# Routed experts of an MXFP8 MoE layer: pairs of tiles regrouped into units of up to four, VectorE operating in PSUM

### Which function is being tuned?

```python
def mxfp8_qdq(x):          # blocks of 32 along the reduction axis
    xb = x.reshape(shp[:-1] + (shp[-1] // 32, 32))
    amax = jnp.max(jnp.abs(xb), axis=-1, keepdims=True)
    exp = jnp.floor(jnp.log2(jnp.where(amax > 0, amax, 1.0)))
    scale = jnp.exp2(jnp.clip(exp - 8.0, -127.0, 127.0))
    q = jnp.clip(xb / scale, -448.0, 448.0).astype(jnp.float8_e4m3fn)
    return (q.astype(x.dtype) * scale).reshape(shp)
...
xq, w13q, w2q = mxfp8_qdq(routed), mxfp8_qdq(w13), mxfp8_qdq(w2)
h13 = jax.lax.ragged_dot(xq, jnp.swapaxes(w13q, 1, 2), counts)
h1, h3 = h13[:, :hidden], h13[:, hidden:]
hq = mxfp8_qdq(jax.nn.silu(h1) * h3)
routed_out = jax.lax.ragged_dot(hq, jnp.swapaxes(w2q, 1, 2), counts)
...
shared = jax.nn.silu(xf @ sw1.T) * (xf @ sw3.T) @ sw2.T
return (shared + routed_sum).reshape(bs, slen, dim)
```

### What was edited?

Tiles are now worked off in 7 units of 1, 2, 2, 2, 2, 2 and 1 pairs. Gates and values go to separate PSUM banks; two units' values take two banks each. VectorE multiplies in PSUM, finds the maxima there, scales there, takes the grid from the upper 16 bits of the values as bfloat16, and adds the grid out of PSUM into SBUF. GpSimd subtracts the grid, which gives bfloat16, VectorE clips that, and GpSimd rescales it. Each step covers 128x1024 elements. The transposes of xr, the transposes of hq and the down projections share two PSUM banks. The shared expert's second projection and its addition move behind the units.

```diff
@@ -101,6 +101,7 @@
...
+        up_g, up_v, pair_a = banks("up_g", [7, 6]), banks("up_v", [0, 2]), banks("pair_a", [4, 5])
         x = sb("x_rows", [P, TT, H])
...
@@ -256,17 +257,36 @@
...
-        hq = [lb[:, 1024 + 256 * i:1280 + 256 * i].bitcast(BF16) for i in range(2)] + [wqb[:, i, :] for i in range(2)]
+        UNITS = [1] + [2] * (RT // 4 - 1) + [1]
+        NU = len(UNITS)
+        unit_pair = [sum(UNITS[:i]) for i in range(NU)]
+        assert sum(UNITS) == RT // 2
+        uf = u[:].rearrange("p c t -> p (c t)")
         lh = hT[:].rearrange("p a i c -> p (a i c)")
-        hh = [lh[:, NQ * i:NQ * (i + 1)] for i in range(2)]
-        hv = [lh[:, NQ * i:NQ * (i + 1)] for i in range(2, 4)]
-        sg = [lh[:, 4 * NQ:5 * NQ], wm[:, 0, :]]
-        hm = [lb[:, 1536 + NQ * i:1536 + NQ * (i + 1)] for i in range(2)]
-        ro = [erow[:, i, :] for i in range(2)]
-        hs = du[:, 0, 768:768 + 4 * 3 * (NQ // QBLOCK)].rearrange("p (j i n) -> p j i n", j=4, i=3)
+        def tiles_of(t, i):
+            return t[:, 0:2 * UNITS[i], :, :]
+        def wide_of(t, i):
+            return t[:, 0:UNITS[i] * NQ]
+        def values(i):
+            first = up_v.banks[i % 2]
+            return psum[:, first:first + UNITS[i], :].rearrange("p a n -> p (a n)")
+        xr = [uf[:, 512 * i:512 * (i + 1)].bitcast(BF16).rearrange("p (t h) -> p t h", h=H) for i in range(4)]
+        xrT = [lb[:, 512 * i:512 * (i + 1)].bitcast(BF16).rearrange("p (t c r) -> p t c r", c=HC, r=P) for i in range(2)]
+        hqT = [lb[:, 1024 + 512 * i:1536 + 512 * i].bitcast(BF16).rearrange("p (t c r) -> p t c r", c=HC, r=P) for i in range(2)]
+        hq = [flat2(wqb), wm[:, 1, :].bitcast(BF16)]
+        hsum = [early[:, 2 * NQ * i:2 * NQ * (i + 1)] for i in range(2)]
+        hgrid = [early[:, 4 * NQ + NQ * i:4 * NQ + NQ * (i + 1)].bitcast(BF16) for i in range(2)]
+        hlow = [early[:, 6 * NQ + NQ * i:6 * NQ + NQ * (i + 1)].bitcast(BF16) for i in range(2)]
+        sg = [lh[:, 2 * NQ * i:2 * NQ * (i + 1)] for i in range(2)]
+        ro = [delta[:, i, :] for i in range(2)]
+        hs = du[:, 1, 0:2 * 3 * (2 * NQ // QBLOCK)].rearrange("p (j i n) -> p j i n", j=2, i=3)
         w2_rows = a["L1_ffn_w2"].rearrange("(g e) (t p) d -> g p e t d", p=P, e=2)
         w13_rows = a["L1_ffn_w13"].rearrange("e (q p) d -> e p q d", p=P)
...
@@ -720,7 +738,74 @@
             pe.wait_ge(texp_ready, 1)
             experts = [nc.tensor.value_load(texp_i[0:1, t:t + 1], min_val=0, max_val=E1 - 1) for t in range(RT)]
-            pe.wait_ge(late_v.emptied, late_v.count(f"sh2{HC - 1}1"))
+            pe.wait_ge(late_a.emptied, len(late_a.turn))
+            pe.wait_ge(late_v.emptied, len(late_v.turn))
+            def rows_transposed(i):
+                pe.wait_ge(ld_rows[i % 4], 16 * (i // 4 + 1))
+                bank = pair_a.take(pe, f"xrT{i}").bitcast(BF16)
+                for t in range(2 * UNITS[i]):
+                    for c in range(HC):
+                        o = (t * HC + c) * P
+                        mm = nc.tensor.transpose(bank[:, o:o + P], xr[i % 4][:, t, c * P:(c + 1) * P], identb[:])
+                mm.then_inc(pair_a.filled, 1)
+            def up_half(i, p, out_, cols):
+                for t in range(2):
+                    e = experts[2 * (unit_pair[i] + p) + t]
+                    for c in range(HC):
+                        mm = nc.tensor.matmul(out_[:, t * HID:(t + 1) * HID], xrT[i % 2][:, 2 * p + t, c, :], w13T[:, bass.ds(e, 1), c, cols],
+                                              start=(c == 0), stop=(c == HC - 1))
+                return mm
+            def up_gates(i):
+                pe.wait_ge(pair_a.emptied, pair_a.count(f"xrT{i}"))
+                for p in range(UNITS[i]):
+                    up_half(i, p, up_g.take(pe, f"gate{i}{p}"), slice(0, HID)).then_inc(up_g.filled, 1)
+            def up_values(i):
+                up_v.take(pe, f"up{i}")
+                for p in range(UNITS[i]):
+                    mm = up_half(i, p, values(i)[:, p * NQ:(p + 1) * NQ], slice(HID, HID2))
+                mm.then_inc(up_v.filled, 1)
+            def quantized_transposed(i):
+                pe.wait_ge(hq_ready, i + 1)
+                bank = pair_a.take(pe, f"hqT{i}").bitcast(BF16)
+                for t in range(2 * UNITS[i]):
+                    for c in range(HC):
+                        o = (t * HC + c) * P
+                        mm = nc.tensor.transpose(bank[:, o:o + P], hq[i % 2][:, t * HID + c * P:t * HID + (c + 1) * P], identb[:])
+                mm.then_inc(pair_a.filled, 1)
+            def down_projection(i):
+                pe.wait_ge(pair_a.emptied, pair_a.count(f"hqT{i}"))
+                for p in range(UNITS[i]):
+                    bank = pair_a.take(pe, f"down{i}{p}")
+                    for t in range(2):
+                        e = experts[2 * (unit_pair[i] + p) + t]
+                        for c in range(HC):
+                            mm = nc.tensor.matmul(bank[:, t * H:(t + 1) * H], hqT[i % 2][:, 2 * p + t, c, :], w2T[:, bass.ds(e, 1), c, :],
+                                                  start=(c == 0), stop=(c == HC - 1))
+                    mm.then_inc(pair_a.filled, 1)
+            rows_transposed(0)
+            rows_transposed(1)
+            up_gates(0)
+            up_values(0)
+            for k in range(NU + 2):
+                if k + 1 < NU:
+                    up_gates(k + 1)
+                if k + 2 < NU:
+                    rows_transposed(k + 2)
+                if k >= 2:
+                    quantized_transposed(k - 2)
+                    down_projection(k - 2)
+                if k + 1 < NU:
+                    up_values(k + 1)
+            pe.wait_ge(up_g.emptied, len(up_g.turn))
+            pe.wait_ge(up_v.emptied, NU)
             for b in range(B):
                 bank = late_v.take(pe, f"shared{b}")
...
@@ -964,28 +999,33 @@
                 take_w(j, late_a)
...
             def take_xrT(i):
...
+                if i >= 2:
+                    act.wait_ge(up_v.filled, up_v.count(f"up{i - 2}"))
+                nc.scalar.copy(tiles_of(xrT[i % 2], i), empty(pair_a, f"xrT{i}").bitcast(BF16)[:, 0:UNITS[i] * 4 * P].rearrange(
+                    "p (t c r) -> p t c r", c=HC, r=P)).then_inc(pair_a.emptied, 1)
+            def gates(i):
+                if i >= 2:
+                    act.wait_ge(product_ready, i - 1)
+                for p in range(UNITS[i]):
+                    nc.scalar.activation(sg[i % 2][:, p * NQ:(p + 1) * NQ], empty(up_g, f"gate{i}{p}"), ACT.Silu).then_inc(up_g.emptied, 1)
             take_xrT(0)
...
+            take_xrT(1)
+            gates(0)
+            for k in range(NU + 2):
+                if k + 1 < NU:
+                    gates(k + 1)
+                if k + 2 < NU:
+                    take_xrT(k + 2)
+                if k >= 2:
+                    i = k - 2
+                    nc.scalar.copy(tiles_of(hqT[i % 2], i), empty(pair_a, f"hqT{i}").bitcast(BF16)[:, 0:UNITS[i] * 4 * P].rearrange(
+                        "p (t c r) -> p t c r", c=HC, r=P)).then_inc(pair_a.emptied, 1)
                     if i >= 2:
...
+                        act.wait_ge(st_rout[i % 2], 16 * (i // 2))
+                    for p in range(UNITS[i]):
+                        nc.scalar.copy(ro[i % 2][:, p * NQ:(p + 1) * NQ], empty(pair_a, f"down{i}{p}")).then_inc(pair_a.emptied, 1)
...
@@ -1401,47 +1441,45 @@
                 dve.wait_ge(late_a.emptied, late_a.count(f"sh0{c}{h}"))
                 v.tensor_tensor(shT[:, c, h * 512:(h + 1) * 512], src, shu[:, c, h * 512:(h + 1) * 512], ALU.mult).then_inc(late_v.emptied, 1)
+            for i in range(NU + 2):
+                new, old, older = i < NU, 1 <= i <= NU, i >= 2
+                if new:
+                    q = hs[:, i % 2, :, 0:UNITS[i] * NQ // QBLOCK]
+                if older:
+                    dve.wait_ge(hlow_ready, i - 1)
+                    r = wide_of(hlow[i % 2], i - 2)
+                    v.tensor_scalar(r, r, QMAX, -QMAX, ALU.min, ALU.max).then_inc(hclip_ready, 1)
+                if old:
+                    m = wide_of(hgrid[(i - 1) % 2], i - 1)
+                    high = values(i - 1).bitcast(U16).rearrange("p (n two) -> p n two", two=2)[:, :, 1]
+                    dve.wait_ge(scaled_ready, i)
+                    masked = mark(v.tensor_scalar(m.bitcast(U16), high, EXP_MASK_HIGH, None, ALU.bitwise_and))
+                if new:
+                    dve.wait_ge(up_v.filled, up_v.count(f"up{i}"))
+                    dve.wait_ge(up_g.emptied, up_g.count(f"gate{i}{UNITS[i] - 1}"))
+                    v.tensor_tensor(values(i), values(i), wide_of(sg[i % 2], i), ALU.mult).then_inc(product_ready, 1)
+                if old:
+                    dve.wait_ge(dstep, masked)
+                    on_grid = mark(v.tensor_scalar(m, m, QSUB, QGRID, ALU.max, ALU.mult))
+                if new:
+                    dve.wait_ge(product_ready, i + 1)
```

(74 more changed lines are left out.)

### Where does the old version spend its time?

How to read it: one execution, slowest core, us unless ns; L and a number is a source line. 1 busy time by engine, 2 the same in 40 slices (tenths; PEclk the granted TensorE clock), 3 DMA queues, 4 the chain that set the end, 5 groups by cost and what they waited for, 6 DMA issues and landing times. The chain is left out here.

```text
span 466.9 us, 4671 instructions
## 1 busy us (share of the span) xinstructions
PE 295.7 (63%) x1467; PEld 193.1 (41%) x1470; DVE 371.1 (79%) x614; ACT 173.2 (37%) x282; POOL 215.8 (46%) x161
## 2 busy tenths in 40 slices
PE   5898994166989989899987605463910934552200
PEld 3455553024578668777763202262400712321100
DVE  0917868999999878996979969989999399999022
ACT  5443266335436644752655012131210233541200
POOL 6354262743343314233233561375076257787474
PEclk9898976559999999999999865965975878875555
DMA  7991000034035615552402030200000312111244
GB/s 179 377 306 63 29 2 0 34 119 140 1 135 181 224 48 200 204 158 91 135 24 67 0 90 1 69 0 1 0 34 34 94 31 67 58 67 47 68 131 139
DMA packets 39242, 42.60 MB, mean 91 GB/s; under 512 B 4090, under 2 KB 35890, under 8 KB 39218
## 3 DMA queue, kind: packets, MB, share of 16 engines
q1 hardware_dynamic: 37170, 37.06, 24.4%
q0 software_dynamic: 2048, 5.25, 3.6%
HBM read 31.81 MB, written 10.49 MB: 91 GB/s over the span
## 5 line engine op out<-in xcount | busy, mean ns | idle before, releaser
L547 PE MATMUL psum<-early,identf 128*128 128x512 f32 x128 | 67.4, 652 | 16.2 <-DVE early L1133 16.2
L1126 DVE TENSOR_TENSOR_SCAN early<-early 128x1024 f32<-128x1024 f32 x27 | 61.6, 2283 | 0.0
L1133 DVE TENSOR_TENSOR early<-psum,early 128x1024 f32<-128x1024 f32 x32 | 38.8, 1213 | 15.1 <-PE psum L547 14.4
L628 PE MATMUL psum<-hT,ring 128*128 128x160 f32 x256 | 45.0, 301 | 2.6 <-ACT xdT L909 2.4
L615 PE MATMUL psum<-xdT,ring 128*128 128x160 f32 x256 | 44.7, 301 | 2.8 <-ACT hT L905 2.7
L615 PEld LDWEIGHTS psum<-xdT,ring 128*128 128x128 f32 x256 | 38.9, 190 | 9.7 <-issue 5.3
L538 PE MATMUL psum<-bc,sel 96*128 96x512 bf16 x64 | 26.2, 419 | 26.0 <-DVE early L1118 12.1
L1517 POOL TENSOR_TENSOR wqb<-wm,wsc 128x1024 bf16<-128x1024 bf16 x11 | 21.0, 1911 | 46.4 <-DVE wm L1110 38.3
L547 PEld LDWEIGHTS psum<-early,identf 128*128 128x128 f32 x128 | 26.5, 209 | 37.7 <-DVE early L1133 17.9
L1505 POOL TENSOR_TENSOR wv<-wv,wm 128x1024 f32<-128x1024 f32 x11 | 23.4, 2131 | 40.4 <-DVE wm L1104 37.6
L628 PEld LDWEIGHTS psum<-hT,ring 128*128 128x128 f32 x256 | 37.9, 190 | 4.6 <-ACT w13T L846 2.8
(11 more groups left out here) (260 smaller groups left out, 720.1 us busy)
## 6 DMA issues: line engine op xcount, KB each, us to landing
ring<-in_L_ffn_wi_dram SPq DMA_DIRECT2D x8, 1024.0 KB, 8.3
ring<-in_L_ffn_wo_dram SPq DMA_DIRECT2D x8, 1024.0 KB, 6.5
wraw<-in_L_ffn_w_dram SPq DMA_DIRECT2D x7, 512.0 KB, 3.6
routed_out<-erow SPq DMA_DIRECT2D x12, 256.0 KB, 2.1
early<-in_L_ffn_w_dram SPq DMA_DIRECT2D x5, 512.0 KB, 3.5
routed<-zeros SPq DMA_DIRECT2D x1, 1536.0 KB, 11.3
du<-routed SPq DMA_DIRECT2D x12, 128.0 KB, 2.4
dispatched<-zeros SPq DMA_DIRECT2D x1, 1280.0 KB, 14.4
```

The costliest lines, as they stand in the source:

```text
L547: mm = nc.tensor.matmul(ssm_y[:, c, :], identf[:], prod[s % 2][:, c, :], start=(n == 0), stop=(n == NS - 1))
L628: mm = nc.tensor.matmul(outputs.bank[:, c * CAP:(c + 1) * CAP], ring_wo[e % 2][:, k, c * P:(c + 1) * P], hT[:, e % 2, k, :], start=(k == 0 ...
L1126: v.tensor_tensor_scan(flat(hst[s % 2]), flat(dA[s % NDA]), flat(dbu[s % 2]), 0.0, ALU.mult, ALU.add).then_inc(scan_done, 1)
L1133: v.tensor_tensor(prod[s % 2], c_spread, hst[s % 2], ALU.mult).then_inc(bc_v.emptied, 1)
```

### How long did it take before?

| what | value |
|---|---|
| median of three runs | 468.6 us |
| profiled execution: its own time / its span | 468.68 us / 466.9 us |
| busy: PE / DVE / ACT / POOL | 295.7 / 371.1 / 173.2 / 215.8 us |
| stretch 370 to 397 us: DVE busy / POOL busy / granted clock | 25.13 of 27 us / 15.86 us / 0.81 |
| stretch 397 to 421 us: DVE busy / POOL busy / granted clock | 23.66 of 24 us / 19.55 us / 0.79 |
| stretch 421 to 441 us: DVE busy / POOL busy / granted clock | 10.70 of 20 us / 11.80 us / 0.54 |
| DVE product of PSUM and SBUF, 128x1024 f32 (L1118) | 1215 ns |
| DVE in the routed stage, 128x512 f32: block maxima (L1425) / scaling (L1443) / clip (L1422) | 675 / 1420 / 833 ns |

### What did the forecast say?

VectorE was taken to bound the routed stage. The units save 12 us, the wider pipeline costs 3 us and an earlier start gives 1 us: 10 us less, 458.6 us, range 453.5 to 464.5.

### Faster or slower?

Change in run time: -0.95%.

The kernel after takes 463.76 us (median of seven runs, 463.14 to 466.44) against 468.6 us before (median of seven), 4.8 us less. The ratio of the runs, which is not the quotient of the two medians, is 0.9905, 95% interval 0.9876 to 0.9934, and makes it 4.5 us. The two intervals overlap. The profiled execution took 463.14 us, the shortest of the seven, with a span of 461.4 us. Of the forecast 10 us less than half was there.

The account below looks back on a forecast made before the run.

Parts of the forecast that it names:

- The period of a full unit, 7.8 us: Routed stage: one full unit replaces two pairs and takes 7.8 us on VectorE, 2.1 us less than their 9.9 us.
- three short operations on block scales: VectorE's work in a full unit: three short operations with the gaps of their links, about 1.1 us.
- the mask: VectorE's work in a full unit: the mask was priced at 0.67 us.
- the 0.3 us allowed for the subtraction: Full unit: 7.5 us of VectorE work taken as 7.8, as GpSimd's subtraction lies between the addition and the next clip.
- the costs allowed for the end of the stage: End of the routed stage: two wide clips and rescalings one behind the other cost about 1.5 us more.
- The four passes over PSUM at 1.215 us: VectorE in a full unit: product, maxima, grid added and scaling, each at 1.215 us, 4.86 us together.
- GpSimd off the path by its busy time: Full unit: GpSimd needs 2.13 + 1.91 = 4.04 us, so it doesn't bound.
- The wider pipeline's ramp, 3 us: Ends of the routed stage: about 1.5 us waiting for the first full unit's projections, about 1.5 us at the end.
- The shared projection moved behind the units, to let them start 1 us earlier: Front of the routed stage: the 8.72 us projection leaves, but row loads issue at 366.50 us, so only about 1 us gained.
- The rival that the loop over GpSimd, TensorE and ScalarE sets the period: Routed stage: the loop from clip to next product sets 10.5 us a unit, 472 us; no own chance, slower 0.06.

Follow-up runs that it names:

- second trace: The kernel after, unchanged, run and traced again: 465.63 us, ratio 0.9936 (0.9913 to 0.9959).

### Why the direction was right and the size was not

**The main cause.** The change gained 3.0 to 4.8 us instead of 10, for the larger part because a 128x32 operation of VectorE, the one that makes the block scales, waits in every full unit for GpSimd's subtraction. It starts 0.05 us behind the subtraction and ends 0.05 us behind it, 2.12 us long. Put ahead of the addition that releases the subtraction, it takes 0.18 us, the period of a full unit falls from 9.08 to 8.08 us, and the kernel takes 460.51 us, 8.6 us below its kernel before. The size of the operation is not the reason: at 128x16 it took 0.17 us with GpSimd idle and 2.12 us beside a full subtraction, and at 128x32 it took 1.15 us beside a subtraction of half the width and 1.15 us.

The Trainium skill, "SBUF — State Buffer", section "Who interferes with whom", says that VectorE and GpSimd share a pair of SBUF ports, which a `tensor_scalar` of VectorE in a mode of two ports needs: "Whoever issues first gets the shared pair for the whole instruction; the other **fully blocks**". It says the same of a VectorE instruction with two SBUF inputs beside a GpSimd instruction that reads SBUF. The traces agree: the wait of 1.95 us (2.12 - 0.17) is that of a block to the end of the other instruction, and with the block scales put first the scaling, which has one operand in PSUM, ran beside the subtraction in 1.23 us.

**The period of a full unit, 7.8 us: the step that failed.** The forecast put three short operations on block scales, with their gaps, at 1.1 us. They measured 0.17 + 2.12 + 0.35 us. The other missed term is the mask, the operation that cuts out the exponents, out of PSUM: it was taken at 0.67 us from the same operation on SBUF and measured 1.22 us. Overlaps at the ends of instructions and the 0.3 us allowed for the subtraction give part of it back, so that 9.08 us came out. Four periods at 1.28 us too much make 5.1 us, and the small last unit held the same wait of 1.95 us. From the first product of the units to the landing of the last store, 9 us were to be saved and 3.0 us were (69.04 to 66.03 us); these two terms make 7.1 us, and about 1.3 us of the costs allowed for the end of the stage did not come. What the mask costs the kernel was not tested by itself. The Trainium skill, "VectorE: DVE Perf Modes", section "Why PSUM operands drop a tier", says that PSUM has a single read port for VectorE, so that such an operand keeps a `tensor_scalar` out of the modes that read through both SBUF ports; 1217 ns against 670 ns agrees.

**The four passes over PSUM at 1.215 us: right. GpSimd off the path by its busy time: right and misleading.** The passes took 1.21 to 1.23 us. GpSimd needed 2.12 + 1.91 us of 9.08 us. It bounded nothing by its load, but it held VectorE by the moment at which it started.

**Where the gain came from.** In the kernel before the same thing had cost more. Of its timeline, GpSimd's addition and VectorE's scaling; then its VectorE operations in the stretch of the pairs (minimum, median, maximum in ns):

```profile
412.22 1.26 POOL L1571 TENSOR_TENSOR hT<-hT,xdT 128x512 f32<-128x512 f32 x1 [0.82 <-DVE xdT L1436]
...
412.55 1.49 DVE L1443 TENSOR_TENSOR hT<-hT,du 128x512 f32<-128x512 f32 x1
```

```profile
L1443 DVE TENSOR_TENSOR hT<-hT,du x12: 691/1486/1493, 374.4 to 427.4; 128x512 f32<-128x512 f32 x12
...
L1422 DVE TENSOR_SCALAR hT<-hT x12: 419/821/1368, 375.7 to 428.9; 128x512 f32<-128x512 f32 x12
...
L1430 DVE TENSOR_SCALAR xdT<-hT x11: 419/671/672, 376.6 to 425.9; 128x512 int32<-128x512 int32 x11
```

Median less minimum is 0.80 + 0.40 + 0.25 = 1.45 us for a pair, 2.9 us for two; the unit waits 1.95 us. Less these waits, two pairs come to about 9.9 - 2.9 = 7.0 us and a unit to 9.08 - 1.95 = 7.13 us. By this reading wider passes and the work in PSUM saved hardly any work on VectorE. They took most two-input operations out of SBUF, and left one small operation in the way. This split is read from the traces and not shown by a run. Only the last 1.95 us were tested, and of them 1.00 us came back, since VectorE then waited 0.71 us for the subtraction ahead of the next clip.

**The wider pipeline's ramp, 3 us: too much.** The forecast let VectorE wait 1.5 us for the first full unit's projections and gave 1.5 us to wider operations at the end. The second product came 3.5 to 3.7 us after the first, against 2.9 us before, at most 0.8 us more, and VectorE hardly waited ahead of it: all wide products together waited 0.1 us. The last scaling ended 11.7 to 12.5 us before the last store landed, against 12.2 us before. So this term hid a part of the error in the period.

**The shared projection moved behind the units, to let them start 1 us earlier.** That did not come. Behind the issue of the row loads the first product took 6.0 to 6.3 us instead of 5.6: the first unit now waits for the transposes of a second, wider load, at a granted clock of 0.50 (1.2 GHz) instead of 1.00, since TensorE had idled where it used to compute the projection. Moved alone, in the kernel before, the projection gave 1.0 us by the ratio (0.9978, 0.9960 to 0.9997) and 0.3 us by the medians; put back in the kernel after, it changed nothing that the interval shows (464.74 us, ratio 0.9909).

**The rival that the loop over GpSimd, TensorE and ScalarE sets the period: not so here.** VectorE's product of the values with the SiLU, which would wait in that case, waited 0.1 us in all full units together. Only with the scales put first, at a period of 8.08 us, did it begin to wait for TensorE, 0.8 us in the whole stage, and one period there was 8.83 us.

**What stays open.** The two sets of runs of the same kernel gave 4.8 and 3.7 us by the medians, 4.5 and 3.0 us by ratios whose intervals overlap. In the traces the stage, from VectorE's first product of the routed rows to the end, is shorter by 2.4 and 3.9 us (132.8 and 131.4 us against 135.3 and 135.2 us). The first trace had 3.0 us more from code ahead of it: there eight convolution matmuls ran at a granted clock of 1.00 in 3.70 us, before at 0.74 in 5.40 us. That is 1.7 of the 3.0 us. In the second trace they took 6.34 us and the lead was gone. Of the seven traces two have 3.70 us there, both of a kernel with the change, and reach VectorE's first product of the routed rows at 328.62 and 329.78 us; in the other five it is 5.15 to 6.34 us, and 331.18 to 332.02 us. A part of the gain in the first profiled execution is therefore luck. Why the clock is granted in one execution and not in another was not found.

### What carries over to other kernels?

When work is split between VectorE and GpSimd, write down for each VectorE instruction whether it reads or writes SBUF in a way that GpSimd can block, and what GpSimd runs at that moment; a tiny operation can cost as much as the longest GpSimd instruction. Put such operations ahead of what releases GpSimd, and fill the time beside it with operations that have an operand in PSUM. Price an operation by a row with the same source memory, and take the minimum and the maximum of a row, not only its mean: here their distance showed the waits.

### What did the runs show of the hardware?

- A 128x32 f32 `tensor_scalar` within SBUF took 0.17 to 0.18 us alone, 1.15 us beside a GpSimd `tensor_tensor` of 1.15 us and 2.12 us beside one of 2.12 us; a `tensor_tensor` with two SBUF inputs, 128x512 f32, took 0.69 us alone and 1.49 us beside one of 1.26 us.
- A `tensor_tensor` with one input in PSUM, 128x1024 f32, took 1.23 us beside the GpSimd instruction of 2.12 us and alone.
- The mask of 128x1024, a uint16 `tensor_scalar` over the upper halves of float32 values, took 0.67 us out of SBUF and 1.22 us out of PSUM.
- After TensorE had idled ahead of the row loads, its granted clock was 0.50 until the first product; with the shared projection there it was 1.00. The time of the kernel moved with the place of the projection by 1.0 us without the change (ratio 0.9978) and by nothing that the interval shows with it.
